# Zeroing DMAs spread over the table tiles, and two sets' index work moved one tile: a graph convolution on one NeuronCore

## The chip, the cores and the metric

The kernel runs on one core of one Trainium2 chip. The metric is the device time in microseconds. Three runs of the kernel before took 604.95, 607.53 and 609.28 us, a median of 607.53 us. Engines: PE is TensorE, DVE is VectorE, ACT is ScalarE, POOL is GpSimd, SP is SyncE.

## The reference, cut to what matters

```python
# x (3125,128) f32; src, dst, edge_type_16 (50000,) int32, sorted by dst
out = x @ w_self.T
weights = einsum('rb,bio->rio', coefficients, bases)      # 16 matrices of 128 x 128
xc  = x[dst]                                              # edge_index = stack([src, dst])
msg = where(edge_type == r, xc @ weights[r])              # one of 16 types for each edge
out = out.at[src].add(msg)                                # row = src receives
result = layernorm(x + out)                               # over the 128 features
```

Each of the 50,000 edges takes the row of its `dst` node, transformed by the matrix of its type, and adds it to its `src` node.

## The kernel before, in words

The kernel first computes a **table** in device memory: for every node and every type the transformed row, 25 tiles of 128 nodes (`NB = 25`), each 128 x 2048 f32, 1 MiB. Then it gathers 391 times 128 rows of it, one row for each edge, and sums them on TensorE with one-hot matrices into PSUM. The gathers come in four sets of edges; for each set the kernel sorts its edges by node block on VectorE and TensorE, which gives the words (index, row) that the gathers and sums read.

**The table stage.** TensorE runs `table_tile(q)` (lines 847 to 867) for q = 0 to 24, twelve matmuls in four banks. ScalarE copies each bank into the SBUF buffer `ytile`, a ring of `RY = 4` tiles (line 470), and bumps the semaphore `y_copied`; for tile q it first waits until the store of tile q - 4 has landed (line 465). SyncE stores each copied tile to the table (line 360). TensorE may write a bank of tile q once ScalarE has copied that bank of tile q - 1.

Between table tiles TensorE does index work for the first two sets (lines 911 to 922). `place_batch(0, b)` multiplies VectorE's one-hots of the first set's 48 tiles of edges, in four batches of 12; `block_prefix(1)` and `left_prefix(1)` are short matmuls that VectorE needs between its steps for the second set; `place_batch(1, b)` is done behind tiles 20 to 24 and, for b = 5 to 9, after them. VectorE works in a fixed order (lines 729 to 778): first set's batches (`batch`, lines 654 to 671), decoding of the first set's words, then `count_blocks(1)`, `count_down(1)`, `positions(1)` and the second set's ten batches. A batch goes into one of two or three buffers and waits until TensorE has consumed the batch that held it.

**The zeroing.** The first set's gathers start once tiles 0 to 19 are stored (`EARLY = 20`), while tiles 20 to 24 are still being made. Those five tiles' part of the table is filled with zeros beforehand: five DMAs of 1 MiB each from a zeroed part of `gath`, issued by GpSimd one right behind the other (lines 398 and 399) when the weights have been read back. SyncE waits for all five (`filled`) ahead of the store of tile 20.

**The gathers.** GpSimd waits for `filled`, for the stores of tiles 0 to 19 and for `need_known`, loads two register values, then issues the 391 indirect DMAs (lines 408 to 427). Every fourth one from the 33rd on waits for a count of TensorE's sums (`summed`), since the rows land in a ring of 32 buffers; the first gather of each set waits for the set's indices.

Of the kernel before, what the change touches and what calls it, by code (L numbers as in the profile page):

```python
# [30 lines left out]
YC = YCOLS // BANK  # L31
# [46 lines left out]
EARLY = NB - PARTIAL  # L78
# [8 lines left out]
BATCHES = [-(-WIDTH[i] // PB) for i in range(BATCHED)]  # L87
# [13 lines left out]
def rgcn(nc, x, src, dst, etype, bases, coefs, w_self, out):  # L101
    ctx = ExitStack()
    with ctx:
# [3 lines left out]
        def sem(name):  # L107
            return ctx.enter_context(nc.semaphore(name))
# [96 lines left out]
        def buffer(i, b):  # L205

            if i == 0:
                return b % 2, b - 2 if b >= 2 else None
            if b == 2:
                return 2, None  # L210
            number = BATCHES[0] + b - 3
            if b < 2:
                number = max(m for m in range(BATCHES[0]) if m % 2 == b)
            return b % 3, number
# [58 lines left out]
        w_ready = [sem(f"w_ready{i}") for i in range(2)]  # L273
# [7 lines left out]
        y_copied = sem("y_copied")  # L281
# [29 lines left out]
        def stored(q):  # L311

            return 16 * (q // RY + 1)
# [58 lines left out]
        @block.gpsimd  # L372
        def _(pool):
            def iota(tile, pattern, base, s, channel=0):
                nc.gpsimd.iota(tile, pattern, base=base, channel_multiplier=channel,
                               allow_small_or_imprecise_dtypes=True).then_inc(s, 1)

            iota(own_i[:, :], [[-IC, BASES]], 0, consts, 1)
            iota(same_i[:, :], [[-1, IC]], 0, consts, 1)
            iota(diag[:, :], [[1, P]], 0, consts, -1)  # L380
            for i in range(1, SETS):
                nc.gpsimd.memset(raw[:, :, FIRST[i]:FRESH[i]], 0).then_inc(pads_ready, 1)
            end = slice(FRESH[LAST] + NEW[LAST] - 1, COLUMNS)
            for part, value in ((src_i, -BIAS), (dst_i, -BIAS // 4), (type_i, 0)):
                nc.gpsimd.memset(part[:, end], value).then_inc(pads_ready, 1)
            iota(iota_slot[:, :, :], [[1, P], [0, 2]], 0, consts)
            iota(iota_tile[:, :, :], [[1, MOST], [0, 2]], 0, consts)
            iota(one_slot[:, :], [[1, P]], 0, late_consts)
            iota(one_tile[:, :], [[1, MOST]], 0, late_consts)
            iota(iota_row[:, :], [[1, BLOCK]], 0, late_consts)  # L390
            nc.gpsimd.memset(gath[:, 0:TYPES, :], 0.0).then_inc(gath_zero, 1)
            iota(iota_node[:, :], [[1, NB * P]], 0, late_consts)

            rows = table.rearrange("(n t) o -> n (t o)", t=TYPES)
            pool.wait_ge(gath_zero, 1)
            pool.wait_ge(w_ready[0], 16)
            pool.wait_ge(w_ready[1], 16)
            for q in range(EARLY, NB):
                pool.dma_start(rows[q * P:(q + 1) * P, :], gath[:, 0:TYPES, :].rearrange("p t o -> p (t o)")).then_inc(filled, 16)

            def gather(n):
                i, t, _ = ORDER[n]
                nc.gpsimd.indirect_dma_start(  # L403
                    out=gath[:, n % RG, :], out_offset=None, in_=table[:, :],
                    in_offset=bass.IndirectOffsetOnAxis(ap=sidx[:, i, t:t + 1], axis=0)
                ).then_inc(gathered[n % RG], 16)

            pool.wait_ge(filled, 16 * PARTIAL)
            for s in range(RY):
                pool.wait_ge(y_stored[s], stored(max(q for q in range(EARLY) if q % RY == s)))  # L410
            pool.wait_ge(need_known, 1)
            needs = [pool.value_load(stores_need[0:1, a:a + 1], min_val=16, max_val=stored(NB - 1 - a)) for a in range(2)]
            for s in range(RY):
                pool.wait_ge(y_stored[s], needs[s > 0])
                nc.gpsimd.nop(nofuse=True)
            for n in range(GATHERS):
                i = ORDER[n][0]
                if n == SET_AT[1]:
                    for s in range(RY):
                        pool.wait_ge(y_stored[s], stored(max(q for q in range(NB) if q % RY == s)))  # L420
                if n in SET_AT:
                    pool.wait_ge(indices_ready, i + 1)
                    nc.gpsimd.nop(nofuse=True)
                if n >= RG and n % GU == 0:
                    pool.wait_ge(summed, min(n + GU, GATHERS) - RG)
                    nc.gpsimd.nop(nofuse=True)
                gather(n)
# [376 lines left out]
        def _(pe):  # L804
# [17 lines left out]
            def block_prefix(i):  # L822
                pe.wait_ge(counts_ready, i + 1)
                last = rank_all[:, 0:BLOCKS * WIDTH[i]].rearrange("p (k c) -> p k c", k=BLOCKS)[:, :, WIDTH[i] - 1]
                nc.tensor.matmul(ps_before, before[:, :], last, start=True, stop=True)
                done = nc.tensor.matmul(ps_total, ones[:, :], last, start=True, stop=True)
                if i == 0:
                    pe.wait_ge(top_ready, 1)
                    done = nc.tensor.matmul(ps_top, top[:, :], ident[:, :], start=True, stop=True)
                done.then_inc(prefix_ready, 1)  # L830

            def left_prefix(i):
                pe.wait_ge(lefts_ready, i + 1)
                c = WIDTH[i]
                nc.tensor.matmul(ps_left, before[:, :], left_rank[:, c - 1:c], start=True, stop=True).then_inc(left_ready, 1)
# [12 lines left out]
            def table_tile(q):  # L848
                if q % 4 == 0:
                    pe.wait_ge(x_low, q // 4 + 1)  # L850
                if q == 0:
                    pe.wait_ge(xT_copied, YC)
                for c in range(YC):
                    if q == 0:
                        pe.wait_ge(w_high, c + 1)
                    else:
                        pe.wait_ge(y_copied, YC * (q - 1) + c + 1)
                    bank = slice(c * BANK, (c + 1) * BANK)
                    nc.tensor.matmul(ps[:, c, :], xT[:, 0, q, :], W_high[:, bank], start=True, stop=False)  # L859
                    nc.tensor.matmul(ps[:, c, :], xT[:, 1, q, :], W_high[:, bank], start=False, stop=False)  # L860
                    if q:
                        nc.tensor.matmul(ps[:, c, :], xT[:, 0, q, :], W_low[:, bank], start=False, stop=True).then_inc(y_made, 1)  # L862
                if q == 0:
                    for c in range(YC):
                        pe.wait_ge(w_low, c + 1)
                        bank = slice(c * BANK, (c + 1) * BANK)
                        nc.tensor.matmul(ps[:, c, :], xT[:, 0, q, :], W_low[:, bank], start=False, stop=True).then_inc(y_made, 1)

            def clear_digits(i):
                nc.tensor.matmul(ps[:, 7, 0:2 * TILES[i]], zeros_h[:, 0:P], zeros_h[:, 0:2 * TILES[i]], start=True, stop=False,  # L870
                                 skip_group_check=True)
# [3 lines left out]
            def place_batch(i, b):  # L875
                buf = buffer(i, b)[0]
                placed_batches[0] += 1
                t = TILES[i]
                pe.wait_ge(batch_ready, placed_batches[0])
                if b == 0:  # L880
                    clear_digits(i)
                for j in range(b * PB, min((b + 1) * PB, t)):
                    q, u = j % PB // 2, j % 2
                    for d in range(2):
                        last = nc.tensor.matmul(ps[:, 7, d * t:(d + 1) * t], slot_buf[buf][d][:, q, :, u], tile_buf[buf][:, q, 0:t, u],  # L885
                                                start=False, stop=False, skip_group_check=True)
                last.then_inc(batch_used, 1)
# [23 lines left out]
            for q in range(NB):  # L911
                table_tile(q)
                if q == 0:
                    left_prefix(0)
                if 4 <= q < 4 + BATCHES[0]:
                    place_batch(0, q - 4)
                if q == 10:
                    block_prefix(1)
                if q == 13:
                    left_prefix(1)  # L920
                if q >= EARLY:
                    place_batch(1, q - EARLY)
# [71 lines left out]
```

## Time and profile before

| | |
|---|---|
| profiled execution | 607.82 us, span 606.0 us |
| median of three runs | 607.53 us (604.95 to 609.28) |
| PE busy | 490.2 us (81%) |
| POOL busy | 397.2 us (66%), of it 385.1 in 391 gathers (line 403) |
| DVE busy | 362.5 us (60%) |
| ACT busy | 332.2 us (55%) |
| DMA | 64.38 MB, mean 106 GB/s |
| chain that ended last | PE 32%, POOL 28%, DMA 13%, issue 12%, DVE 9%, ACT 5% |

The DMA line of the page is high only in the first six of its 40 slices of 15 us (248 to 417 GB/s) and about 53 GB/s in most of the rest: the table stage moves most of the bytes, and then the gathers take 64 KB each. The busy share of an engine is an average over both stages. "Issue" in the chain is time in which an engine waited for nothing that the profile shows.

### The profile page before, as it was taken

What the parts mean: (1) busy time and instruction counts of PE and PEld (TensorE: products, weight loads), DVE (VectorE), ACT (ScalarE), POOL (GpSimd) and SP (SyncE); (2) the same over time, 40 slices, a digit from 0 to 9 for tenths busy, and PEclk for the clock granted to TensorE, in tenths of its full rate; (3) what the DMA queues carried; (4) which work ended last, traced back from release to release, by engine and by line L of the source; (5) the groups of instructions that cost most, each with busy time, mean ns of one, the idle gap of its engine ahead of it and who ended that gap; (6) DMA issues with size and microseconds to landing.
All of it is one profiled execution on the core that took longest, in us unless ns stands there. A gap on an engine that the chain in (4) does not pass through costs nothing.

```text
span 606.0 us, 11191 instructions
## 1 busy us (share of the span) xinstructions
PE 490.2 (81%) x3473; PEld 424.8 (70%) x3473; DVE 362.5 (60%) x1344; ACT 332.2 (55%) x788; POOL 397.2 (66%) x416
## 2 busy tenths in 40 slices
PE   6999999767868786755886678867789999999873
PEld 3778788567757675645675567656669999999763
DVE  8977968899966676559666766753322232223251
ACT  3857875004996767400277776760615676663742
POOL 6100007787777777778777777777777777777772
PEclk9999999778987879896669989998769999999876
DMA  8799996311111111211111111111111221111133
GB/s 248 266 417 417 396 377 265 99 44 54 54 53 51 53 55 53 55 52 40 53 53 54 53 53 54 54 53 53 53 53 54 55 56 53 54 53 53 53 90 96
DMA packets 26204, 64.38 MB, mean 106 GB/s; under 512 B 9034, under 2 KB 15028, under 8 KB 22308
## 3 DMA queue, kind: packets, MB, share of 16 engines
q0 software_dynamic: 13232, 30.89, 17.4%
q1 hardware_dynamic: 11300, 30.54, 13.1%
q10 hardware_dynamic: 1616, 2.23, 1.2%
q8 instruction: 32, 0.52, 0.3%
q14 instruction: 24, 0.20, 0.1%
HBM read 29.53 MB, written 34.11 MB: 105 GB/s over the span
## 4 chain that ended last, share of the span: by engine, by line
PE 32%; POOL 28%; DMA 13%; issue 12%; DVE 9%; ACT 5%; POOLq 0%; ACTq 0%; DVEq 0%
POOL gath L403 28%; PE ps L954 12%; DMA gath<-table,sidx 8%; PE ps L958 7%; ACT slotoh L477 3%; PE ps L859 3%; PE ps L860 3%; PE ps L862 3%; DVE x_sb L726 3%; DMA table<-ytile 2%; PE ps L885 2%; DMA bases_sb<-in_bases 1%; DMA weights<-ytile 1%; PE ps L899 1%; DMA ytile<-weights 1%
## 5 line engine op out<-in xcount | busy, mean ns | idle before, releaser
L403 POOL DMA_INDIRECT gath<-table,sidx x391 | 385.1, 985 | 186.5 <-issue 105.1
L954 PE MATMUL ps<-gath,x_sb 128*128 128x128 f32 x1512 | 276.0, 327 | 81.9 <-DVE x_sb L726 34.4
L954 PEld LDWEIGHTS ps<-gath,x_sb 128*128 128x128 f32 x1512 | 227.9, 224 | 116.8 <-issue 116.1
L726 DVE TENSOR_SCALAR x_sb<-iota_row,srow 128x256 f32<-128x256 f32 x378 | 136.4, 366 | 205.5 <-PE ps L954 199.7
L477 ACT ACTIVATE slotoh<-bases_sb,code_f 128x128 f16<-128x128 f16 x522 | 165.0, 389 | 141.2 <-DVE tileoh L683 139.4
L958 PE MATMUL ps<-gath,ytile 128*128 128x128 f32 x650 | 75.6, 276 | 1.6 <-DMA gath<-table,sidx 1.3
L958 PEld LDWEIGHTS ps<-gath,ytile 128*128 128x128 f32 x650 | 73.6, 192 | 3.1 <-issue 2.8
L486 ACT ACTIVATE ytile<-iota_node,snode 128x3200 f32<-128x3200 f32 x13 | 38.5, 2962 | 65.1 <-PE ps L958 46.1
L683 DVE TENSOR_SCALAR tileoh<-one_tile,tile_f 128x138 f16<-128x138 f16 (+1 forms) x261 | 73.5, 284 | 0.0
L470 ACT COPY ytile<-ps 128x512 f32<-128x512 f32 x100 | 56.9, 594 | 23.0 <-PE ps L862 9.5
L682 DVE TENSOR_SCALAR bases_sb<-one_slot,slot_f 128x128 f16<-128x128 f16 x261 | 66.7, 256 | 0.1
L899 PE MATMUL ps<-tileoh,slotoh 128*128 128x138 f16 (+1 forms) x522 | 66.4, 236 | 0.0
L899 PEld LDWEIGHTS ps<-tileoh,slotoh 128*128 128x128 f16 x522 | 50.2, 107 | 3.8
L859 PE MATMUL ps<-W_high,xT 128*128 128x512 f32 x100 | 40.6, 406 | 2.6 <-ACT ytile L470 2.6
L860 PE MATMUL ps<-W_high,xT 128*128 128x512 f32 x100 | 39.6, 396 | 0.0
L862 PE MATMUL ps<-W_low,xT 128*128 128x512 f32 x96 | 37.9, 395 | 0.0
L488 ACT ACTIVATE ytile<-ytile 128x3200 f32<-128x3200 f32 x13 | 37.3, 2870 | 0.4
L859 PEld LDWEIGHTS ps<-W_high,xT 128*128 128x128 f32 x100 | 18.8, 188 | 7.2 <-ACT ytile L470 2.8
L507 ACT ACTIVATE ytile<-ps 128x128 f32<-128x128 f32 x25 | 6.5, 275 | 27.8 <-PE ps L954 15.5
L860 PEld LDWEIGHTS ps<-W_high,xT 128*128 128x128 f32 x100 | 18.8, 188 | 3.9
L862 PEld LDWEIGHTS ps<-W_low,xT 128*128 128x128 f32 x96 | 18.0, 188 | 4.4
L885 PE MATMUL ps<-tileoh,slotoh 128*128 128x118 f16 (+1 forms) x260 | 14.2, 211 | 1.9 <-DVE slotoh L669 1.9
(145 smaller groups left out, 290.9 us busy)
## 6 DMA issues: line engine op xcount, KB each, us to landing
table<-ytile SPq DMA_DIRECT2D x25, 1024.0 KB, 5.7
gath<-table,sidx POOLq DMA_INDIRECT x391, 2.5
table<-gath POOLq DMA_DIRECT2D x5, 1024.0 KB, 12.2
out<-ytile SPq DMA_DIRECT2D x6, 256.0 KB
weights<-ytile SPq DMA_DIRECT2D x2, 512.0 KB, 5.7
ytile<-weights SPq DMA_DIRECT2D x2, 512.0 KB, 4.5
bases_sb<-in_bases ACTq DMA_DIRECT2D x1, 512.0 KB, 5.7
x_sb<-in_x ACTq DMA_DIRECT2D x1, 256.0 KB, 6.2
```

The source lines that it names most:

```text
L403: nc.gpsimd.indirect_dma_start(out=gath[:, n % RG, :], out_offset=None, in_=table[:, :], in_offset=bass.IndirectOffsetOnAxis(ap=sidx[:, i, ...
L470: nc.scalar.copy(ytile[:, s, c * BANK:(c + 1) * BANK], ps[:, c, :]).then_inc(y_copied, 1)
L477: last = nc.scalar.activation(slotoh[:, d, turn % RP, :], oneslot[:, turn % PB, :], ACT.Copy, scale=code_f[:, d, j:j + 1])
L682: nc.vector.tensor_scalar(oneslot[:, turn % PB, :], one_slot[:, :], slot_f[:, j:j + 1], None, ALU.is_equal)
L683: nc.vector.tensor_scalar(tileoh[:, turn % RP, 0:TILES[i]], one_tile[:, 0:TILES[i]], tile_f[:, j:j + 1], None, ALU.is_equal).then_inc(oneh ...
L726: nc.vector.tensor_scalar(rowoh[:, m % RR, :], iota_row[:, :], srow[:, i, t:t + 1], None, ALU.is_equal).then_inc(rowoh_ready, 1)
L859: nc.tensor.matmul(ps[:, c, :], xT[:, 0, q, :], W_high[:, bank], start=True, stop=False)
L860: nc.tensor.matmul(ps[:, c, :], xT[:, 1, q, :], W_high[:, bank], start=False, stop=False)
L862: nc.tensor.matmul(ps[:, c, :], xT[:, 0, q, :], W_low[:, bank], start=False, stop=True).then_inc(y_made, 1)
L899: last = nc.tensor.matmul(ps[:, 7, d * t:(d + 1) * t], slotoh[:, d, turn % RP, :], tileoh[:, turn % RP, 0:t], start=False, stop=False, ski ...
L954: last = nc.tensor.matmul(acc[:, bass.ds(col + c * P, P)], rowoh[:, m % RR, c * P:(c + 1) * P], gath[:, n % RG, :], start=False, stop=Fals ...
L958: last = nc.tensor.matmul(acc[:, q * P:(q + 1) * P], nodeoh[:, w % 2, q * P:(q + 1) * P], gath[:, n % RG, :], start=False, stop=False, ski ...
```

## The change

GpSimd no longer waits for the weights' read-back (`w_ready`) ahead of the zeroing, but, ahead of each of the five DMAs, for ScalarE's copies: of tile 0, 3, 6, 9 and 12. TensorE places the first set's four batches behind table tiles 3 to 6 and not 4 to 7, and does the second set's two prefixes behind tiles 9 and 12 and not 10 and 13.

```diff
             pool.wait_ge(gath_zero, 1)
-            pool.wait_ge(w_ready[0], 16)
-            pool.wait_ge(w_ready[1], 16)
             for q in range(EARLY, NB):
+                pool.wait_ge(y_copied, YC * (3 * (q - EARLY) + 1))
                 pool.dma_start(rows[q * P:(q + 1) * P, :], gath[:, 0:TYPES, :].rearrange("p t o -> p (t o)")).then_inc(filled, 16)
...
                 if q == 0:
                     left_prefix(0)
-                if 4 <= q < 4 + BATCHES[0]:
-                    place_batch(0, q - 4)
-                if q == 10:
+                if 3 <= q < 3 + BATCHES[0]:
+                    place_batch(0, q - 3)
+                if q == 9:
                     block_prefix(1)
-                if q == 13:
+                if q == 12:
                     left_prefix(1)
```

In the changed kernel the lines behind the first piece have a number lower by one. On GpSimd, before: its last constant, the five zeroing DMAs, and what stands between them and the first gather (`stores_need` is the register value loaded).

```order
18 L375 IOTA iota_node 128x3200
19 L399 DMA table<-gath 128x2048 [waits w_ready1,w_ready0,gath_zero]
20 L399 DMA table<-gath 128x2048 x4
21 L412 TENSOR_LOAD stores_need [waits y_stored2,y_stored3,y_stored1,need_known,y_stored0,filled]
22 L412 ISA x2
23 L412 TENSOR_LOAD stores_need
24 L412 ISA x2
25 L403 DMA gath<-table,sidx 128x128 [waits y_stored0,y_stored1,y_stored2,y_stored3,indices_ready]
```

The same place after the change.

```order
18 L375 IOTA iota_node 128x3200
19 L398 DMA table<-gath 128x2048 [waits y_copied,gath_zero]
20 L398 DMA table<-gath 128x2048 [waits y_copied] x4
21 L411 TENSOR_LOAD stores_need [waits y_stored2,y_stored3,y_stored1,need_known,y_stored0,filled]
22 L411 ISA x2
23 L411 TENSOR_LOAD stores_need
24 L411 ISA x2
25 L402 DMA gath<-table,sidx 128x128 [waits y_stored0,y_stored1,y_stored2,y_stored3,indices_ready]
```

Nothing moved past anything: each of the five DMAs has a wait of its own now. On TensorE, before, the end of table tile 3 and the start of tile 4 (the matmul that waits for `x_low` is tile 4's first):

```order
62 L859 MATMUL ps<-W_high,xT 128x512 [waits y_copied]
63 L860 MATMUL ps<-W_high,xT 128x512
64 L862 MATMUL ps<-W_low,xT 128x512
65 L859 MATMUL ps<-W_high,xT 128x512 [waits y_copied,x_low]
66 L860 MATMUL ps<-W_high,xT 128x512
```

After the change, the same matmuls:

```order
62 L858 MATMUL ps<-W_high,xT 128x512 [waits y_copied]
63 L859 MATMUL ps<-W_high,xT 128x512
64 L861 MATMUL ps<-W_low,xT 128x512
65 L869 MATMUL ps<-zeros_h 128x96 [waits batch_ready]
66 L884 MATMUL ps<-tileoh,slotoh 128x48 x24
67 L858 MATMUL ps<-W_high,xT 128x512 [waits y_copied,x_low]
68 L859 MATMUL ps<-W_high,xT 128x512
```

The clearing of the words' bank and the first batch's 24 matmuls moved from behind tile 4 to ahead of it.

## Rows read from the trace of the kernel before

**Rows 1.** GpSimd in order of time: start, length in us, line, [idle before <- releaser].
```profile
92.58 1.02 POOL L403 DMA_INDIRECT gath<-table,sidx  x1 [67.60 <-DMA table<-ytile]
...
116.10 0.94 POOL L403 DMA_INDIRECT gath<-table,sidx  x1 [0.30 <-issue]
...
132.55 3.74 POOL L403 DMA_INDIRECT gath<-table,sidx  x1 [0.30 <-PE ps L954]
...
282.34 4.12 POOL L403 DMA_INDIRECT gath<-table,sidx  x1 [0.30 <-issue]
...
595.59 0.95 POOL L403 DMA_INDIRECT gath<-table,sidx  x1 [0.30 <-issue]
```

**Rows 2.** Gathers by line, 92 to 117 us, then 150 to 590: count, busy, mean ns.
```profile
L403 POOL DMA_INDIRECT gath<-table,sidx x15 | 20.2, 1347 | 71.9 <-DMA table<-ytile 67.6 <-issue 4.3
...
L403 POOL DMA_INDIRECT gath<-table,sidx x348 | 335.2, 963 | 106.0 <-issue 92.9 <-PE ps L954 12.2 <-PE ps L958 0.9
```

**Rows 3.** Waits over the whole span: us in total, times, longest us.
```profile
POOL gath L403 <- PE ps L954: 12.8, 42, 0.3
...
ACT ytile L470 <- DMA table<-ytile: 8.1, 5, 3.2
```

**Rows 4.** Stretches of the table stage: length, engines' busy us, then PEclk, DMA share, GB/s.
```profile
22.00:27.00 5.00, 3.86 (x19) 2.95 (x18) 4.33 (x18) 5.00 (x14) 2.86 (x5) 1.00 0.73 282
27.00:31.00 4.00, 4.00 (x19) 3.22 (x18) 3.96 (x7) 3.54 (x8) 0.00 (x0) 1.00 1.02 424
31.00:46.00 15.00, 13.53 (x112) 10.58 (x111) 11.29 (x17) 7.83 (x15) 0.00 (x0) 1.00 1.01 419
46.00:71.00 25.00, 25.00 (x148) 20.10 (x145) 20.66 (x90) 19.85 (x36) 0.00 (x0) 1.00 1.00 413
71.00:90.00 19.00, 19.00 (x101) 15.40 (x101) 13.59 (x22) 14.62 (x26) 0.00 (x0) 1.00 0.91 372
```

**Rows 5.** Table stores by line: all, tile 19's alone; then the zeroing. ns min/median/max, starts.
```profile
L360 SPq DMA_DIRECT2D table<-ytile x25: 319/319/332, 27.1 to 104.8; - x25
...
L360 SPq DMA_DIRECT2D table<-ytile x1: 319/319/319, 85.2 to 85.2; - x1
...
DMA to landing us min/median/max: 3.9/3.9/3.9
...
L399 POOL DMA_DIRECT2D table<-gath x5: 543/543/738, 22.1 to 24.4; - x5
...
DMA to landing us min/median/max: 6.5/12.2/20.9
```

**Rows 6.** GpSimd's register loads ahead of the first gather, same columns.
```profile
L412 POOLq TENSOR_LOAD <-stores_need x2: 603/844/1084, 89.3 to 90.6; - x2
```

**Rows 7.** ScalarE in order of time: copies of tiles 6, 7, 18 and 19.
```profile
45.66 2.06 ACT L470 COPY ytile<-ps 128x512 f32<-128x512 f32 x4 [1.46 <-DMA table<-ytile]
48.11 2.05 ACT L470 COPY ytile<-ps 128x512 f32<-128x512 f32 x4 [0.40 <-DMA table<-ytile]
...
79.71 2.63 ACT L470 COPY ytile<-ps 128x512 f32<-128x512 f32 x4 [0.17 <-PE ps L862]
82.51 2.63 ACT L470 COPY ytile<-ps 128x512 f32<-128x512 f32 x4 [0.17 <-PE ps L862]
```

**Rows 8.** TensorE in order of time: first set's first batch, and tile 6's start.
```profile
37.01 0.78 PE L885 MATMUL ps<-tileoh,slotoh 128*128 128x48 f16 x24
...
42.78 0.49 PE L859 MATMUL ps<-W_high,xT 128*128 128x512 f32 x1 [1.47 <-ACT ytile L470]
```

**Rows 9.** VectorE in order of time: batches (L661, L669), counts (L582), second prefix's input (L626).
```profile
37.83 0.46 DVE L661 TENSOR_TENSOR tileoh<-tile_h,iota_tile 128x576 f16<-128x576 f16 x1 [3.57 <-PE ps L885]
...
53.61 3.94 DVE L582 TENSOR_TENSOR_SCAN rank<-ones,inblk 128x118 f32<-128x118 f32 x13
...
66.77 0.40 DVE L626 TENSOR_TENSOR_SCAN left_rank<-ones,leftover 128x118 f32<-128x118 f32 x1
...
114.90 0.82 DVE L669 TENSOR_TENSOR slotoh<-bases_sb,code_lo 128x1280 f16<-128x1280 f16 x1
```

## The prediction

> **What bounds the kernel now.** I read the page's list of groups first, then GpSimd's instructions in order of time, then the waits, and last the DMA load by stretches, since the change sits in the table stage. The timeline of GpSimd [rows 1] shows the backbone: the first gather starts at 92.58 us, the 391st at 595.59 us, and the span ends at 606.0 us. From 150 us on a gather takes 963 ns [rows 2] and the next one starts 0.30 us behind it [rows 1], so one goes out about every 1.25 us, as the last ones do. The waits say that GpSimd stood at most 0.3 us at a time for TensorE's sums, 42 times, 12.8 us in all [rows 3], and 0.30 us is what stands between any two gathers. So for five sixths of the span GpSimd's issuing is the bound, TensorE, VectorE and the index work have room, and the time is the start of the first gather, plus 391 gathers, plus a tail of 10 us. A change to the table stage is worth what it moves the first gather, and what it changes of how fast the gathers go.
>
> The early gathers are slow: 15 of them from 92 to 117 us mean 1347 ns against 963 [rows 2]. From the first at 92.58 to the fifteenth at 116.10 [rows 1] there are 14 steps, 17.5 us at 1.25, and it took 23.5: 6.0 us lost. The loss ends with VectorE's last batch of one-hots for the second set, 114.90 + 0.82 = 115.7 us [rows 9], so it is 6.0 in 23.1 us, 0.26 a microsecond.
>
> What releases the first gather? The row of its first gather names a table store and puts 67.60 us on it [rows 1]. By the code it needs the stores of tiles 0 to 19, and the zeroing, landed. Tile 19 is copied from 82.51 to 85.14 [rows 7], its store is issued at 85.2 and lands 3.9 us later [rows 5], at 89.1. Then come two register loads (0.6 and 1.1 us [rows 6]) and the small waits around them: 3.5 us in all up to 92.58. That tail is not touched.
>
> **What sets tile 19's landing.** Two limits run side by side. The first is production: from tile 18 to tile 19 the copies start 2.80 us apart [rows 7]. The second is the DMA engines: they are full from 27 to 71 us (shares 1.02, 1.01 and 1.00 at 424, 419 and 413 GB/s), and only from 71 to 90 us do they have slack, 0.91 at 372 GB/s [rows 4]. A table tile is 1 MiB, so the store of one needs 2.47 us at 424 GB/s and 2.54 at 413, against 2.80 for making it. The stores alone leave a tenth of the DMA engines free, and five more MiB are put into that.
>
> **The change, part by part.**
>
> *The zeroing moved from 22 us to the copies of tiles 0, 3, 6, 9 and 12.* Removed: from 22 to 27 us, when no table store exists (the first is issued at 27.1 us [rows 5]), the DMA engines now move 5 x 282 = 1.41 MB of zeros [rows 4]. That head start is lost. Kept: the same five MiB, all in front of tile 19's store. So after the change 25 MiB (20 stores, 5 zeroings) must pass between the first store's issue and tile 19's landing. A lone store takes 3.9 us, 2.5 of them transfer, so 1.4 are fixed. The end is 27.1 + 1.4 + 25 x r. The lower end for r is the 2.45 us between the landings behind which ScalarE's copies start at 45.66 and 48.11 [rows 7]: 89.8 us. The upper end is 2.54: 92.0 us. The mean of the full stretches, 416 GB/s, is 2.52. I take 2.50, between them and nearer to the mean, which is over many stores: **91.0 us** against 89.1, so the first gather comes 1.9 us later, at 94.5.
>
> *What production gains.* The early zeroing hurts the ring of four table buffers: ScalarE waited 8.1 us in 5 stalls for a store to land [rows 3]. Most of it was absorbed by TensorE's and ScalarE's slack; TensorE itself stood 1.47 us [rows 8]. With one zeroing at a time a store meets at most one of them. I give TensorE's loop 1.5 us back. Alone, that would land tile 19 at 87.6 us. It is under 91.0, so the DMA limit is the later one, and this gain does not reach the first gather. It does end the table loop and VectorE's batches 1.5 us sooner, at 114.2 us, as the last five batches are paced by TensorE's loop. The slow early gathers then last from 94.5 to 114.2, 19.7 us x 0.26 = 5.1 us lost instead of 6.0: **0.9 us back**.
>
> The Trainium skill has a rule that speaks for a better drain (DMA: Bandwidth & Descriptors, "Anatomy of one DMA — SWDGE (gpsimd) path"): a DMA takes about 2.0 us plus its bytes at 436 GB/s. By it a MiB is 2.40 us and 25 of them end at 27.1 + 2.0 + 60.1 = 89.2 us, so that the first gather would be at 92.7 and not 94.5. No stretch of this trace reaches 436 GB/s, the best is 424 [rows 4], so the sum stays with the rows.
>
> *GpSimd's new waits.* Five waits for ScalarE's count stand ahead of five issues. Nothing queued behind them is needed before 89 us, and the last is released with tile 12's copy, at about 63 us. Cost: nothing; with the cover gone it would be the issue time of one (0.54 to 0.74 us [rows 5]). Each issue may meet VectorE's batches; a gather stretched by such work took 3.74 and 4.12 us [rows 1], which would put the last zeroing 3.6 us later, still over 15 us ahead of need. It took 6.5 us from issue to landing when the queue was empty [rows 5], so about 72 us. SyncE asks for it before tile 20's store at some 86 us: no wait.
>
> *The first set's words one tile earlier.* The instructions are the same in number, TensorE runs them at another place. The risk is a wait for VectorE. It has its second batch ready in time; the third waited 3.57 us for a buffer [rows 9], and that wait shortens, as TensorE consumed the first batch at 37.01 us [rows 8] and now does so one tile of 2.80 us sooner. Cost nothing.
>
> *The second set's prefixes at 9 and 12.* VectorE must have its counts by the end of tile 9. Before it had them at 53.61 + 3.94 = 57.55 us, 0.8 us ahead of need; it now starts up to 3 us sooner and needs them at about 54 to 55: from nothing to 1 us of wait for TensorE. From there to the second prefix it needs 8.5 us (58.7 to 66.77 + 0.40 [rows 9]), three tiles at 2.80. Taken at nothing: TensorE's loop is not the later limit. The indices of the second set come up to 1.5 us sooner, which nobody waits for.
>
> **Sum.** +1.9 (first gather) - 0.9 (early gathers) = +1.0 us. The profiled execution took 607.82 us, which gives 608.8; it lay 0.3 above the median of 607.53, so for the median I say **608.5 us**. The gathers are GpSimd's, so TensorE's clock does not enter.
>
> **Rivals.**
> - *The DMA engines drain better than the mean.* At 2.45 us a MiB tile 19 lands at 89.8: +0.7 for the first gather, -0.6 for the early ones (20.9 us x 0.26 = 5.4 lost): 607.6. For it: stores 2.45 us apart [rows 7]; against: 413 GB/s over 25 us [rows 4]. Chance 0.22. By the fit of the Trainium skill (DMA: Bandwidth & Descriptors, "Anatomy of one DMA — SWDGE (gpsimd) path") it would be +0.1 and -0.4: 607.2.
> - *The zeroing is hidden wholly.* Production alone decides: first gather at 87.6 + 3.5 = 91.1, 1.5 us sooner, and the early loss unchanged: 606.0. It needs the DMA engines to carry 25 MiB in 59 us, 2.36 each, more than any stretch showed. Chance 0.08.
> - *A collision comes or goes.* Two gathers took 3.74 and 4.12 us [rows 1], 2.8 and 3.2 more than usual, by chance of what VectorE did then. If the shift removes one: 605.5; if it adds one: 611.6. Chance 0.15, both ways alike.
> - *Slower: two queues on full engines drain worse.* GpSimd's and SyncE's queue now overlap until about 72 us, not until 45 (24.4 + 20.9 [rows 5]). If the price of a MiB rises, every store pays: the ring is four deep, ScalarE then waits at each tile, and the first gather follows. It decides from the price at which 27.1 + 1.4 + 25r + 3.5 - 0.9 exceeds 92.58 by 6.1 us, r = 2.70. At 2.93, a sixth over the best spacing, it would be 27.1 + 1.4 + 73.3 + 3.5 = 105.3, less 1: 619. Against it: 31 to 46 us, when both queues were full, moved 419 GB/s [rows 4], no worse than one queue alone. Chance 0.05.
> - *Nothing to see.* The zeroings go out as bunched as before because GpSimd gets through late: the same bytes, the same sum.
>
> **Chances and range.** My forecast has 0.50, the first four rivals 0.22, 0.08, 0.15 and 0.05, in their order; the fifth is inside the forecast. One per cent, 6.1 us, is about what a measurement of this kernel can tell from no change (the three runs lie between 604.95 and 609.28). Faster by more than that needs more than the whole of production's gain and a collision gone: 0.04. Slower: the bad drain and a little: 0.06. Same: 0.90. The range goes from a collision gone with a good drain, 605, to one more with the upper price of a MiB, 611.8.
>
> **What would show it.** In the changed trace: the DMA share at 1.00 from 28 to about 90 us, tile 19's store landing 5 us or more behind its issue where it was 3.9; the first gather between 93.3 and 95.5; the first 15 gathers' mean a little lower; ScalarE's waits for stores no longer at tiles 4 to 8 alone but spread; steps of 1.25 us after that, and GpSimd's waits for TensorE at 0.3. I am wrong if the first gather starts before 92, or if gathers wait for indices or sums.

## The result and the profile after

The changed kernel took 610.31 us at the median of 22 runs (605.55 to 612.07), the kernel before 606.56 (604.43 to 610.33, also 22). The medians are 3.75 us apart; the ratio, which goes with the means (609.36 and 606.76), is 1.0043, with a 95% interval from 1.0024 to 1.0063: slower by 2.6 us, within 1.5 and 3.8. Every ratio below is likewise against runs of the kernel before that were taken together with the run in question. The profiled execution took 610.11 us with a span of 608.3 us, against 607.82 and 606.0: 2.3 us more.

GpSimd in order of time in the changed kernel, with the columns of [rows 1]: the first and the fifth zeroing, the first gather, the thirteenth, the one long gather, and the last.

```profile
27.69 0.74 POOL L398 DMA_DIRECT2D table<-gath  x1 [17.78 <-ACT ytile L469]
...
63.82 0.53 POOL L398 DMA_DIRECT2D table<-gath  x1 [8.31 <-ACT ytile L469]
95.93 1.80 POOL L402 DMA_INDIRECT gath<-table,sidx  x1 [31.57 <-DMA table<-ytile]
...
116.34 0.95 POOL L402 DMA_INDIRECT gath<-table,sidx  x1 [0.30 <-issue]
...
282.03 5.39 POOL L402 DMA_INDIRECT gath<-table,sidx  x1 [0.30 <-issue]
...
597.77 0.94 POOL L402 DMA_INDIRECT gath<-table,sidx  x1 [0.30 <-issue]
```

The first gather starts 3.35 us later than in [rows 1] (95.93 against 92.58), and the last one 2.2 us later (597.77 against 595.59). So the whole loss stands at the start of the gathers, and a part of it is given back on the way. At about 116.2 us both kernels leave the slow stretch: there the kernel before issues its fifteenth gather and the changed one its thirteenth. The changed kernel has lost 5.4 us up to its fifteenth, not 6.0: 0.6 back. The other 0.6 us comes behind it: the long gather of 3.74 us has gone (2.8 us back), the one of 4.12 has become 5.39 (1.3 lost), and small steps that I did not follow cost 1.0 more.

Tile 19's store, then the zeroings, by line in the changed kernel, as in [rows 5].

```profile
L360 SPq DMA_DIRECT2D table<-ytile x1: 319/319/319, 85.4 to 85.4; - x1
...
DMA to landing us min/median/max: 7.1/7.1/7.1
...
L398 POOL DMA_DIRECT2D table<-gath x5: 531/533/741, 27.7 to 63.8; - x5
...
DMA to landing us min/median/max: 8.4/10.0/11.3
```

The store of tile 19 is issued at 85.4 us, 0.2 later than before, but takes 7.1 us to land where it took 3.9. It lands at 92.5 against 89.1. The busy times by stretch, as in [rows 4], show why.

```profile
22.00:27.00 5.00, 3.85 (x19) 2.94 (x18) 4.34 (x18) 5.00 (x14) 0.00 (x0) 1.00 0.02 3
27.00:31.00 4.00, 4.00 (x19) 3.22 (x18) 3.96 (x7) 3.54 (x8) 0.74 (x1) 1.00 0.81 328
31.00:46.00 15.00, 15.00 (x151) 11.88 (x150) 13.91 (x25) 10.46 (x18) 0.69 (x2) 1.00 1.01 416
46.00:71.00 25.00, 25.00 (x111) 20.06 (x110) 22.36 (x91) 18.29 (x33) 1.46 (x3) 1.00 1.01 415
71.00:90.00 19.00, 17.58 (x93) 13.74 (x93) 8.97 (x12) 13.07 (x25) 0.00 (x0) 1.00 1.01 420
90.00:96.00 6.00, 6.00 (x47) 4.72 (x46) 5.37 (x7) 3.94 (x7) 0.07 (x1) 1.00 0.98 401
```

From 22 to 27 us the DMA engines move nothing (3 GB/s against 282), from 27 to 31 their share is 0.81 against 1.02, and the debt is paid from 71 to 90 us, where they now stand at 1.01 and 420 GB/s and had slack before (0.91, 372). TensorE, full there before, now misses 1.4 us.

What the two queues moved from 27 to 92.5 us in the changed kernel (packets, MB, share of 16 engines): q1 carries SyncE's table stores, q0 GpSimd's zeroing.

```profile
q1 hardware_dynamic: 2958, 21.61, 80.3%
q0 software_dynamic: 720, 5.24, 19.2%
```

The 5.24 MB are the five MiB of the zeroing. Twenty stores are 20.97 MB; the other 0.64 MB belong to the store of tile 20, whose copy was done at 88.2 us, and they went through ahead of the last bytes of tile 19.

ScalarE's copies of tiles 13, 16 and 19 in the changed kernel, and its waits for stores.

```profile
65.02 2.05 ACT L469 COPY ytile<-ps 128x512 f32<-128x512 f32 x4 [1.49 <-DMA table<-ytile]
...
75.45 2.05 ACT L469 COPY ytile<-ps 128x512 f32<-128x512 f32 x4 [2.50 <-DMA table<-ytile]
...
82.75 2.62 ACT L469 COPY ytile<-ps 128x512 f32<-128x512 f32 x4 [0.18 <-DMA table<-ytile]
...
ACT ytile L469 <- DMA table<-ytile: 6.7, 7, 2.5
```

The stalls have not gone, they have moved: 8.1 us in 5 stalls at the early tiles [rows 3] have become 6.7 us in 7 stalls at tiles 13 to 19. The ring of four buffers meets the DMA engines' backlog at the end of the loop instead of at its start, and the loop ends no sooner: the last table store is issued at 105.05 us, before at 104.8 [rows 5].

### The profile page after: what moved, and what is told of

It is laid out like the page before. It is cut to its first block, busy times and chain, and to the rows that moved or that the text cites. A ratio compares the mean times of both kernels' runs of the same rounds, so it can differ in the third digit from the quotient of the medians.

```text
span 608.3 us, 11191 instructions
## 1 busy us (share of the span) xinstructions
PE 488.7 (80%) x3473; PEld 424.6 (70%) x3473; DVE 360.5 (59%) x1344; ACT 331.5 (54%) x788; POOL 396.1 (65%) x416
## 4 chain that ended last, share of the span: by engine, by line
PE 32%; POOL 29%; DMA 12%; issue 12%; DVE 8%; ACT 5%; POOLq 0%; ACTq 0%; DVEq 0%
POOL gath L402 29%; PE ps L953 12%; DMA gath<-table,sidx 8%; PE ps L957 7%; ACT slotoh L476 4%; PE ps L858 3%; PE ps L861 3%; PE ps L859 3%; DMA table<-ytile 2%; PE ps L884 2%; DVE x_sb L725 2%; DMA bases_sb<-in_bases 1%; DMA weights<-ytile 1%; DMA ytile<-weights 1%; DVE rank L581 1%
## 5 line engine op out<-in xcount | busy, mean ns | idle before, releaser
L682 DVE TENSOR_SCALAR tileoh<-one_tile,tile_f 128x138 f16<-128x138 f16 (+1 forms) x261 | 70.4, 275 | 0.0
L681 DVE TENSOR_SCALAR bases_sb<-one_slot,slot_f 128x128 f16<-128x128 f16 x261 | 68.5, 264 | 0.1
L398 POOL DMA_DIRECT2D table<-gath x5 | 2.9, 579 | 51.5 <-ACT ytile L469 51.5
```

The costliest lines, as they stand in the source:

```text
L681: nc.vector.tensor_scalar(oneslot[:, turn % PB, :], one_slot[:, :], slot_f[:, j:j + 1], None, ALU.is_equal)
L682: nc.vector.tensor_scalar(tileoh[:, turn % RP, 0:TILES[i]], one_tile[:, 0:TILES[i]], tile_f[:, j:j + 1], None, ALU.is_equal).then_inc(oneh ...
```

## The experiments

The theory after the result: **the DMA engines' bytes set tile 19's landing.** From the first table store on they have 25 MiB in a line, and whatever the zeroing moved before that store is a head start. The rivals: the moved index work is what costs; or the lateness of a zeroing costs, by what it does to the stores beside it. One table first; each time is read from the kernel's own trace, in us. Of together_12, spread_double and no_zero_all there is one run each, so their traces are read and their times are not compared.

| kernel | tile 19's store issued | landed | first gather | lost by 15th gather | gathers over 2 us | span |
|---|---|---|---|---|---|---|
| before | 85.2 | 89.1 | 92.6 | 6.0 | 3.74, 4.12 | 606.0 |
| changed | 85.4 | 92.5 | 95.9 | 5.4 | 5.39 | 608.3 |
| spread_only | 85.5 | 92.7 | 96.1 | 5.3 | 4.27, 3.57 | 609.2 |
| place_only | 85.0 | 88.9 | 92.4 | 6.0 | 3.73, 5.40 | 608.3 |
| together_0 | 88.9 | 92.8 | 96.3 | 6.0 | 3.57 | 607.0 |
| two_early | 83.5 | 88.1 | 91.3 | 5.7 | 3.73, 3.57 | 604.3 |
| together_12 | 88.3 | 99.5 | 103.4 | 4.4 | 5.18 | 614.7 |
| spread_double | 97.9 | 105.0 | 108.6 | 5.2 | 4.90 | 620.5 |
| no_zero_all | 83.7 | 87.6 | 110.7 | 1.2 | 4.27, 5.40 | 620.7 |
| two_early_gaps | 83.5 | 88.0 | 91.3 | 5.7 | none | 600.1 |
| before_gaps | 85.3 | 89.2 | 92.7 | 6.0 | none | 601.6 |
| after_gaps | 85.5 | 92.6 | 96.0 | 5.4 | none | 602.9 |
| half_gaps | 83.4 | 87.6 | 90.9 | 6.0 | none | 599.0 |
| batch_gaps | 83.6 | 88.1 | 91.3 | 5.9 | none | 599.7 |

(The 4.27 of no_zero_all is the fifteenth gather behind the first; "lost" is the time from the first to the fifteenth less 14 times 1.25.)

### Which half of the change costs

spread_only: the changed kernel with the index work put back.

```diff
+                pool.wait_ge(y_copied, YC * (3 * (q - EARLY) + 1))
                 pool.dma_start(rows[q * P:(q + 1) * P, :], ...).then_inc(filled, 16)
```

> The zeroing spread as in the change, the index work placed as before. If the lost head start of the DMA engines is the cause, this carries the whole loss: tile 19's store lands at 92.5 us (+-0.5, as in the changed kernel), the first gather starts at 95.9, and the time is 2 to 3 us above the kernel before (ratio 1.003 to 1.005). If the moved index work is the cause, the first gather starts at 92.6 as before and the ratio is 1.000.

Measured: tile 19 landed at 92.7, first gather 96.1, median 611.01 us, ratio 1.0081 (1.0051 to 1.0111). The start is the changed kernel's. The ratio is above the 1.003 to 1.005 that I gave; its interval meets that of the changed kernel (1.0024 to 1.0063). Its profile has two long gathers, of which more below, but so has that of the kernel before, so they do not explain it; what does was not looked for.

place_only: the kernel before with the index work of the change.

```diff
-                if 4 <= q < 4 + BATCHES[0]:
-                    place_batch(0, q - 4)
-                if q == 10:
+                if 3 <= q < 3 + BATCHES[0]:
+                    place_batch(0, q - 3)
+                if q == 9:
                     block_prefix(1)
-                if q == 13:
+                if q == 12:
                     left_prefix(1)
```

> The five zeroings together at 22 us as before, the index work placed as in the change. Head start theory: tile 19's store lands at 88.6 to 89.6 us, first gather at 92 to 93, ratio 0.999 to 1.001. If the placement costs: first gather at 94 or later, ratio about 1.004.

Measured: landed at 88.9, first gather 92.4, median 606.87 us, ratio 1.0000 (0.9977 to 1.0024). The placement is worth 0.2 us of start and nothing that the time shows. The first gathers of the two:

```profile
96.14 1.72 POOL L402 DMA_INDIRECT gath<-table,sidx  x1 [31.61 <-DMA table<-ytile]
```

```profile
92.40 1.02 POOL L403 DMA_INDIRECT gath<-table,sidx  x1 [67.02 <-DMA table<-ytile]
```

The first is spread_only's, the second place_only's: the zeroing alone moves the start.

### Head start, or spreading?

together_0: all five at once again, but only when tile 0 is copied.

```diff
-            pool.wait_ge(w_ready[0], 16)
-            pool.wait_ge(w_ready[1], 16)
+            pool.wait_ge(y_copied, YC)
```

> All five zeroings issued one behind the other, but only when tile 0 is copied (about 27 us): the head start is lost, the spreading is not done. Head start theory: the DMA engines carry the same 25 MiB behind the first store, tile 19's store lands at 92 to 93 us and the first gather starts at 95.5 to 96.5, as in the changed kernel, though ScalarE stands longer for stores early (over 8 us). If it is the spreading (a zeroing late in the loop delays the last stores), tile 19 lands near 89.5 and the first gather starts near 93.

Measured: landed at 92.8, first gather 96.3, median 608.8 us, ratio 1.0031 (1.0007 to 1.0055). This is the experiment that decides between them: nothing is spread and no zeroing is late, only the head start is gone, and the whole loss is there. ScalarE stalled for 12.0 us, longest 4.7, and tile 19's store was issued 3.5 us later than in the changed kernel, yet it landed within 0.3 us of it. Its issue and landing, ScalarE's waits for stores, ScalarE's copy of tile 19, and two stretches:

```profile
L360 SPq DMA_DIRECT2D table<-ytile x1: 319/319/319, 88.9 to 88.9; - x1
...
DMA to landing us min/median/max: 3.9/3.9/3.9
...
ACT ytile L469 <- DMA table<-ytile: 12.0, 6, 4.7
...
86.21 2.63 ACT L469 COPY ytile<-ps 128x512 f32<-128x512 f32 x4 [0.17 <-PE ps L861]
...
31.00:71.00 40.00, 35.15 (x237) 27.62 (x235) 28.77 (x92) 24.95 (x45) 0.00 (x0) 1.00 1.01 417
71.00:90.00 19.00, 19.00 (x84) 15.35 (x84) 15.52 (x32) 15.59 (x27) 0.00 (x0) 1.00 0.95 393
```

The way to the landing is another one, though. In the changed kernel the store of tile 19 stands in line behind other bytes (7.1 us). Here it lands in 3.9 us as in the kernel before, the DMA share from 71 to 90 us is 0.95 and not 1.01, and ScalarE's copies of tiles 11 to 19 wait for TensorE alone. The backlog made ScalarE stand at tiles 5 to 10 and TensorE miss 4.9 us up to 71 us, and the loop came out that much later. So the lost head start is paid in both: by early stalls of the loop here, by the line at the end there. That the two come out within 0.3 us of each other follows from neither alone; I did not work it out.

together_12: the same with `YC * 13`, at tile 12's copy.

> All five zeroings issued together, only when tile 12 is copied (about 63 us). Head start theory: until then the stores leave the DMA engines some 0.3 us idle for each tile, about 3 to 4 us that are lost too, and from 67 us on 12 MiB (7 stores, 5 zeroings) are left at 2.5 us each: tile 19's store lands at 96 to 98 us and the first gather starts at 99.5 to 101.5. If only what a zeroing does to the store beside it counted, the last stores would be free of it or not by chance, and tile 19 would land where it does in the changed kernel, 92.5.

Measured: landed at 99.5, first gather 103.4, 616.62 us (one run). The direction and the mechanism held, the size was larger than I gave (96 to 98): the engines are idle for longer when nothing but stores is there. The two stretches of that kernel:

```profile
27.00:64.00 37.00, 37.00 (x247) 29.69 (x246) 31.27 (x93) 28.37 (x50) 0.00 (x0) 1.00 0.83 341
64.00:99.00 35.00, 31.20 (x164) 24.43 (x163) 22.32 (x45) 20.56 (x38) 2.86 (x5) 0.95 1.00 412
```

With no zeroing the stores fill the DMA engines to 0.83; 0.17 of 37 us is 6.3 us of them unused. The landing is 7.0 us later than the changed kernel's.

spread_double: a second zeroing of the same size behind each, into a tensor that nothing reads.

```diff
+                pool.dma_start(spare_rows[(q - EARLY) * P:(q - EARLY + 1) * P, :], ...).then_inc(filled, 16)
```

> The changed kernel, but each zeroing is followed by a second one of the same size into a tensor of its own that nothing reads: 30 MiB behind the first store and not 25. If the DMA engines' bytes set tile 19's landing, it comes 5 x 2.5 = 12.5 us later, at 105 us, and the first gather at 108.4. If there is still slack in the engines, less than 12.

Measured: landed at 105.0, first gather 108.6, 622.26 us (one run). Five MiB more cost 12.5 us of landing, 2.5 each, as was said. There was no slack left in the engines in the changed kernel.

no_zero_all: no zeroing, and the first gather waits for all 25 tiles.

> No zeroing at all; the first gather waits for all 25 table tiles instead of 20, so the time is longer by 12 to 16 us and only the table stage is to be read. It shows production alone: tile 19's store issued at 83 to 83.7 us and landing 3.9 us later, at 87 to 87.6; ScalarE has no wait for a store. The distance to 92.5 us is then what the spread zeroing costs, to 89.1 what the early one costs. The first gather starts near 110; the loss of the early gathers ends with VectorE's last batch (about 113.5), so they lose 1 us or so and not 6.

Measured: tile 19's store issued at 83.7, landed at 87.6, no wait of ScalarE for a store, first gather 110.7, 622.64 us (one run). Production alone lands tile 19 at 87.6 us. The early zeroing costs 1.5 us on top of that, the spread one 4.9. In the kernel before, too, tile 19's landing is thus set by TensorE's loop: its store lands 3.9 us behind its issue, and the 1.5 us are what TensorE missed from 31 to 46 us [rows 4]. And the early gathers, which here start when VectorE's batches are nearly over, lost 1.2 us instead of 6.0.

### A version between the two

two_early: two zeroings at 22 us, the others behind tiles 2, 5 and 8, index work as before.

```diff
             for q in range(EARLY, NB):
+                if q >= EARLY + 2:
+                    pool.wait_ge(y_copied, YC * (3 * (q - EARLY - 2) + 3))
```

> Two zeroings at 22 us as before, the other three behind the copies of tiles 2, 5 and 8. Head start theory: the engines are busy from 23.5 us again, so the head start is back and each store meets fewer zeroings: tile 19's store lands at 88.5 to 89.5 us, the first gather at 92 to 93, ratio 0.998 to 1.001. If spreading itself costs: first gather at 94 or later.

Measured: landed at 88.1, first gather 91.3, median 605.59 us, ratio 0.9984 (0.9955 to 1.0013), which can't be told from no change in time; in the trace the first gather starts 1.3 us sooner. Its stretch from 22 to 27 us has the head start again, and the next two are full:

```profile
22.00:27.00 5.00, 3.85 (x18) 2.83 (x17) 4.46 (x18) 5.00 (x14) 1.30 (x2) 1.00 0.74 295
27.00:31.00 4.00, 4.00 (x19) 3.22 (x18) 3.97 (x7) 3.54 (x8) 0.00 (x0) 1.00 0.99 410
31.00:46.00 15.00, 15.00 (x130) 11.92 (x129) 11.27 (x17) 10.70 (x19) 1.06 (x2) 1.00 1.02 417
```

Two zeroings are enough to fill the head start (295 GB/s from 22 to 27 us, 282 with five), and TensorE, which missed 1.5 us of the third stretch before [rows 4], misses nothing. So the spreading is worth something once the head start is kept: tile 19 lands 1.0 us sooner than in the kernel before.

### The long gathers

place_only has a span of 608.3 us with the first gather at 92.4, 2.3 us above the kernel before with the same start. The difference is one gather of 5.40 us where the kernel before has 4.12, and small steps. Every profile so far has one such gather between 281 and 295 us, and five of the nine (before, spread_only, place_only, two_early, no_zero_all) another near 131. Each time VectorE runs the 13 operations of a count-down (line 606, a step of the sort that the third and fourth set get while the gathers run), with six one-hots for TensorE's next sums between them, without a pause. In the changed kernel, VectorE at the train's start, its last operation and what follows:

```profile
281.60 0.59 DVE L605 SCALAR_TENSOR_TENSOR rank<-rank,base,inblk 128x124 f32<-128x124 f32 x2
282.12 0.33 DVE L725 TENSOR_SCALAR x_sb<-iota_row,srow 128x256 f32<-128x256 f32 x1
...
286.28 0.33 DVE L605 SCALAR_TENSOR_TENSOR rank<-rank,base,inblk 128x124 f32<-128x124 f32 x1
286.64 0.93 DVE L610 TENSOR_TENSOR rank<-rank 128x744 f32<-128x744 f32 x1
```

The train ends at 286.61 us, and there VectorE waits for its own result. The gather that began at 282.03 ends at 287.42, 0.8 us behind that. It is 0.8 us in the kernel before too: its trains end at 135.47 and 285.64 us, its gathers at 132.55 + 3.74 = 136.29 and 282.34 + 4.12 = 286.46 [rows 1]. It is 0.8 us for all 14 long gathers of the nine profiles.

But a train does not always hold a gather. The other four of the nine kernels (changed, together_0, together_12, spread_double) run the third set's train without a pause as well, and the four or five gathers inside it take 0.94 to 0.99 us. In the changed kernel, that train's start and two of these gathers:

```profile
130.66 0.67 DVE L605 SCALAR_TENSOR_TENSOR rank<-rank,base,inblk 128x138 f32<-128x138 f32 x2
...
133.23 0.98 POOL L402 DMA_INDIRECT gath<-table,sidx  x1 [0.31 <-issue]
...
135.77 0.99 POOL L402 DMA_INDIRECT gath<-table,sidx  x1 [0.30 <-issue]
```

In these four a gather starts within 0.1 us behind the train's start, in the other 14 trains none does. What makes a train hold a gather was not tried.

two_early_gaps: VectorE waits for its own last result behind every second of those operations, in the third and fourth set.

```diff
                     if k % 2:
+                        if i >= BATCHED:
+                            step(last)
                         more()
```

> Two zeroings at 22 us and three behind tiles 2, 5 and 8, and on VectorE, in the third and fourth set's count-down, a wait for its own last result behind every second of the 13 long operations, so that they no longer run back to back. In the runs so far one gather in each of these two trains of operations lasts 3.6 to 5.4 us and ends with the train, in most runs. If VectorE's unbroken train keeps GpSimd out, no gather is over 2 us there, 2.5 to 4 us are back for each train: 598 to 601 us, ratio 0.986 to 0.992. If the long gathers have another cause, they stay, and the ratio is that of the two early zeroings, 0.996 to 1.001. First gather at 91 to 92 in both.

Measured: median 601.81 us, ratio 0.9917 (0.9880 to 0.9954) where two_early had 0.9984; behind the fifteenth no gather over 1.64 us. Nothing else was changed against two_early, so it takes VectorE's unbroken train to keep a gather: 14 of the 18 unbroken trains of the nine profiles held one, and none of the 12 broken ones of the six kernels with such pauses. To have the effect of the zeroing alone, the same edit went into the two kernels of this case.

before_gaps:

> The kernel before with the same waits on VectorE, the zeroing at 22 us. Two long gathers (3.74 and 4.12 us in its profile) go: first gather at 92.6 us, span 601 to 602, ratio 0.990 to 0.994. If the long gathers were not what VectorE's trains cost, the ratio is 1.000.

after_gaps:

> The changed kernel with the waits behind every second of VectorE's 13 long operations in the count-downs, which take the long gathers out. Then only the start of the gathers should be left of the change: first gather at 95.9 us, no gather over 2 us behind the fifteenth, about 91 per cent of a microsecond (0.6) back on the early ones: span 604 to 605, ratio 0.995 to 0.999, and 2.5 to 3 us above the kernel before with the same waits. If the change also costs elsewhere in the gathers, the distance to that kernel is over 4 us.

Measured: before_gaps 602.65 us (ratio 0.9912, 0.9881 to 0.9942; six runs from 602.00 to 603.52), after_gaps 605.96 us (0.9967, 0.9950 to 0.9984; twelve runs from 604.66 to 606.69). The distance is **3.3 us** by the medians (3.1 by the means), and the first gathers are 3.3 us apart:

```profile
92.70 1.02 POOL L403 DMA_INDIRECT gath<-table,sidx  x1 [67.64 <-DMA table<-ytile]
```

```profile
96.01 1.80 POOL L402 DMA_INDIRECT gath<-table,sidx  x1 [31.58 <-DMA table<-ytile]
```

(before_gaps, then after_gaps.) VectorE in after_gaps has its pause of 0.04 us behind each pair:

```profile
280.83 0.59 DVE L605 SCALAR_TENSOR_TENSOR rank<-rank,base,inblk 128x124 f32<-128x124 f32 x2
281.46 0.35 DVE L727 TENSOR_SCALAR x_sb<-iota_row,srow 128x256 f32<-128x256 f32 x1
```

after_gaps spreads over 2.0 us, the changed kernel over 6.5. So most of the spread of the kernels of this case, wider than the effect in question, went with the long gathers; run by run, their number was not seen.

half_gaps: two_early_gaps without the wait for the second half of the weights.

```diff
             pool.wait_ge(w_ready[0], 16)
-            pool.wait_ge(w_ready[1], 16)
```

> Two early zeroings and the waits on VectorE, but the zeroing issued when the first half of the weights is read back, some 1.7 us sooner. The engines get that much more head start, up to 0.7 MB: tile 19's store lands at 87.6 (what it takes without any zeroing) to 88.0 us, the first gather at 90.9 to 91.3, ratio 0.990 to 0.993. If the zeroing gets in the way of the second half of the weights, the table loop starts later and the ratio is 0.993 or more.

Measured: tile 19 landed at 87.6, first gather 90.9, median 601.34 us, ratio 0.9895 (0.9865 to 0.9925). It lands as early as with no zeroing: five MiB hidden wholly. It is 1.3 us below before_gaps and 4.6 below after_gaps, and the fastest median of all, about 1% faster than the kernel before and 1.5% faster than the changed one.

batch_gaps: two_early_gaps with such waits behind each operation of the second set's batches too.

```diff
+                if i == 1:
+                    step(last)
```

> Two early zeroings, the waits in the count-downs, and the same kind of wait behind each operation of the second set's ten batches, where the first 14 gathers lose 5.7 us. If VectorE's unbroken operations hold the early gathers up there too, the mean of those gathers falls from 1.35 us towards 1.1 and 2 to 3 us are back: ratio 0.985 to 0.989. If each single operation of 0.95 us holds a gather up, a wait between them does little: ratio 0.990 to 0.993. VectorE's batches end up to 1 us later, which has slack.

Measured: 602.1 us, ratio 0.9899 (0.9868 to 0.9931), the early gathers lost 5.9 us and not 5.7. That fits the second of my two readings: pauses between the operations bring nothing, so it is not the train that slows these gathers. Nor is it the table stores, which the DMA engines carry at the same time: in the kernel before the last one has landed by 110.3 us (issued at 104.8), and a later gather, still beside VectorE's batches, is as slow as the ones ahead of it, with the DMA share at 0.16:

```profile
111.09 1.56 POOL L403 DMA_INDIRECT gath<-table,sidx  x1 [0.31 <-issue]
...
109.00:115.70 6.70, 3.67 (x48) 3.26 (x48) 6.63 (x9) 0.00 (x0) 5.48 (x5) 0.82 0.16 43
```

The first gather behind VectorE's last batch takes 0.94 us again [rows 1]. What within a single operation of 0.95 us holds a gather up was not tried.

## Why the prediction was right or wrong, point by point

- **No change beyond 1%, slightly slower**: right in sign and within the range; the size, +1.0 us, was too small. The ratio says +2.6 (1.5 to 3.8), the pair without long gathers +3.3. The first gather came at 95.93 us, outside the 93.3 to 95.5 that I had named. That the profiled pair differs by 2.3 us only is in part luck: its long gathers gave 1.5 us back.
- **The DMA engines' drain sets tile 19's landing**: right for the changed kernel (7.1 us from issue to landing, share 1.01), and together_12 and spread_double bear it out. The step was mis-sized: 91.0 forecast, 92.5 measured. The price of a MiB was nearly right: 415 to 420 GB/s from 31 to 90 us are 2.53 to 2.50 us. Half a microsecond of the 1.5 is that I had gone below the mean rate (416 GB/s, 2.52 us). The rest is a term that I had put at nothing: I gave the line to 25 MiB alone, and 0.64 MB of tile 20's store, 1.5 us at that rate, went through ahead of tile 19's end. Against it, 0.6 us came back in the 1.4 us that I had called fixed, as the engines already moved 0.26 MB from 27 to 28.5 us. The Trainium skill (DMA: Bandwidth & Descriptors, "Anatomy of one DMA — SWDGE (gpsimd) path") gives 436 GB/s for the bytes of a DMA, by which I estimated 2.40 us a MiB. The trace does not agree: the stretches of the two kernels reach 424 GB/s at most [rows 4], 2.47 us a MiB.
- **The slack that the stores leave**: I read a tenth, from 71 to 90 us alone. Where TensorE also does index work the stores leave more: in together_12, with no zeroing yet, the share from 27 to 64 us is 0.83. It did not enter the sum.
- **Production gains 1.5 us and ends the loop sooner**: wrong. The gain exists (no_zero_all issues tile 19's store at 83.7, two_early at 83.5), but the ring of four ties the loop to the DMA engines, and the backlog met it at tiles 13 to 19. I had treated two coupled limits as if only the later one's end mattered, and let the other run on free. The loop ended 0.2 us later.
- **Early gathers give back 0.9 us**: too much, it was 0.6. It came from the later start and not from an earlier end of VectorE's batches, which hang on the same loop and ended 0.2 us later.
- **New waits of GpSimd, the move of the index work**: cost nothing that the time shows; place_only shows it for the second.
- **A collision comes or goes**: I gave it as a rival at 3 us a piece. It did happen in the profiled pair: the gather of 3.74 us is gone, and the one of 4.12 became 5.39. Its size was about right: the 14 long gathers took 2.6 to 4.5 us more than usual. Its weight was not, since all nine profiles without pauses have at least one. Which of the trains hold a gather stays open, but what it takes could be removed from the kernel.
- **The bad drain with two queues**: fell. With both queues at work the changed kernel moved 416 and 415 GB/s (31 to 71 us), with the stores' nearly alone 420 (71 to 90). The 2.93 us of that rival are a fifth over the best spacing of 2.45, not a sixth.

## What to carry to other kernels

Where a store stream all but fills the DMA engines (0.83 to 0.91 here), count bytes before moving a transfer, those of the next store too: a zeroing taken out of the idle stretch ahead of the stream cost 3.4 us of landing when spread and 3.7 when not. Spreading paid only with the head start kept, 1.0 us. Fill the idle stretch with just as much as it holds and spread the rest. And when runs of a kernel scatter by more than the effect, look for single instructions of unusual length in one profile before asking for more runs.

## What the runs showed of the hardware that was not expected

A gather issued by GpSimd, 0.94 us as a rule, lasted 3.6 to 5.4 us beside 14 of 18 trains in which VectorE ran 19 instructions of 0.3 us back to back, and ended 0.8 us behind the train each time; beside the other four it took 0.94 to 0.99 us. A wait of VectorE for its own result behind every third of them, a pause of 0.04 us, took the long gathers away (ratio 0.9912 on the kernel before). The Trainium skill (SBUF — State Buffer, "Who interferes with whom") says that VectorE and GpSimd contend for a shared pair of ports by an exclusive lock, which a VectorE instruction in a mode with two ports takes for its whole length. The trace agrees that VectorE's work can hold GpSimd's up, but the hold outlasted any one instruction (0.3 us) by ten times or so. That it is this lock is argued, not shown. In the batches, with instructions of 0.95 us, the same kind of gap brought nothing (5.9 us lost with, 5.7 without).
